# A two-pass transformer block: the second pass with stages at other steps, experts' units alternating between engines, and maxima handed over in two sets

## The diff under test

The stages begin at other steps. The layer norm and the mean squares of the first stage become a stage of their own (`norm`), for sample b + 2, in steps 13 to 15, with a loop of one round more; the rest of the first stage moves from steps 5 to 10 to steps 1 to 7, and makes k before v. The reciprocals of the softmax sums move from steps 4 to 8 to steps 7 to 9. Relays are one chunk in each of steps 12 to 14 and 0 to 4. Chunk 6 of the scores joins step 5. The maxima go over in two sets of four chunks with one semaphore each; the second set's transfers, and the load of x2, come after the restack in SyncE's order. An experts' unit n is now done in step n; even units are added by VectorE (experts 0, 1, 4, 5), odd ones scaled by ScalarE. The final sums are done in steps 12 to 15 of the same round, and x1 is read again into the buffer of the softmax sums (`l_t`) rather than into `hn`. The down product goes to the buffer `o_p` rather than `t_p`.

```diff
-SCORES_AT = [[0], [1], [2], [3], [4], [5], [6, 7]] + [[] for _ in range(9)]
+SCORES_AT = [[0], [1], [2], [3], [4], [5, 6], [7]] + [[] for _ in range(9)]
-RELAY_AT = {0: (2, 6), 1: (6, 10), 2: (10, 13), 3: (13, 16), ROUND - 1: (0, 2)}
-INVERSE_AT = (4, 5, 5, 6, 6, 7, 8, 8)
+RELAY_AT = (12, 13, 14, 0, 1, 2, 3, 4)
+INVERSE_AT = (7, 7, 7, 8, 8, 8, 9, 9)
-EXPERTS_AT = [[]] + [[n] for n in range(2)] + [[2, 3]] + [[n] for n in range(4, ROUND)]
-VALUES_AT = (4, 5, 7, 8)
+VALUES_AT = (3, 4, 5, 6)
+ADDED_AT = [[], [0]] + [[s] if s % 2 == 0 else [] for s in range(2, ROUND)]
+SCALED_AT = [[], [], [1]] + [[s] if s % 2 else [] for s in range(3, ROUND)]
...
+def five_stages(eng, a_round):
+    for b in range(-2, B + 2):
+        a_round(b, *(0 <= b + n < B for n in (2, 1, 0, -1, -2)))
...
+            def maxima_in(b, h):
+                sp.wait_ge(max_t_done.sem, max_t_done.at(b, h + 1))
+                for quad in range(4):
+                    cols = slice(GC * quad, GC * (quad + 1))
+                    sp.dma_start(q_fin[T_ROW:T_ROW + ROWS[1] + 1:ROWS[1], 4 * h:4 * h + 4, :].bitcast(F32)
+                                 .rearrange("u i (j n) -> u (i j) n", n=P)[:, :, cols],
+                                 max_rows[1 - h][cols, :]).then_inc(max_in[h].sem, 16)
...
+            def a_round(b, norm, first, attention, output, experts):
+                if experts and b >= 3:
+                    store(b - 3)
                 if output:
                     # wait for the outputs, then eight moves of o_raw to o_t and l_t
...
+                if first:
+                    sp.wait_ge(xf_biased.sem, xf_biased.at(b + 1, 1))
+                    sp.dma_start(xf_d[bass.ds(b + 1, 1)].rearrange("b (j p) d -> p (b j) d", p=P), xf[:, :, :]) \
+                        .then_inc(xf_out.sem, 16)
+                if attention:
+                    maxima_in(b, 0)
+                if first:
+                    if attention:
+                        sp.wait_ge(q_relaid.sem, q_relaid.at(b, CH))
+                        sp.wait_ge(k_relaid.sem, k_relaid.at(b, CH))
+                    restack(b + 1, q_stage, Q_PARTS, q_p, q_hi, q_lo, q_stacked)
+                    restack(b + 1, k_stage, K_PARTS, k_p, k_hi, k_lo, k_stacked)
+                if attention:
+                    maxima_in(b, 1)
                 if output:
                     sp.wait_ge(xf_out.sem, xf_out.at(b - 1, 16))
                     if experts:
                         sp.wait_ge(acc_done.sem, acc_done.at(b - 2, 2 * NT))
                     sp.dma_start(x2[:, :, :], xf_d[bass.ds(b - 1, 1)]...)
+                if norm:
+                    # x1 and the shift and scale rows of b + 2
...
                 if experts:
+                    # the gate row; after o_norm of b - 1, x1 of b - 2 into x1_tail (l_t)
...
             def scores_t(b, i):
+                if i % 4 == 0:
+                    pe.wait_ge(max_in[i // 4].sem, max_in[i // 4].at(b, 16 * 4))
                 if i == 0:
-                    pe.wait_ge(max_in.sem, max_in.at(b, 16 * 8))
                     pe.wait_ge(max_done.sem, max_done.at(b, 2 * CH))
...
             def experts_part(b, n, part):
-                pair, j = n // NT, n % NT
+                pair, j = n // CH * 2 + n % 2, n % CH // 2
...
+            def combine(b, j):        # GpSimd, steps 12 to 15: + acc, * gate_bc, + x1_tail
```

More of the change, by code:

```diff
@@ L56 @@
 CH, GC = 8, 32
-SCORES_AT = [[0], [1], [2], [3], [4], [5], [6, 7]] + [[] for _ in range(9)]
+SCORES_AT = [[0], [1], [2], [3], [4], [5, 6], [7]] + [[] for _ in range(9)]
 TRANSPOSED_FROM = 8
-RELAY_AT = {0: (2, 6), 1: (6, 10), 2: (10, 13), 3: (13, 16), ROUND - 1: (0, 2)}
-INVERSE_AT = (4, 5, 5, 6, 6, 7, 8, 8)
+RELAY_AT = (12, 13, 14, 0, 1, 2, 3, 4)
+VALUES_AT = (3, 4, 5, 6)
+INVERSE_AT = (7, 7, 7, 8, 8, 8, 9, 9)
 KEEP_AT = (10, 12, 14, 15)
-EXPERTS_AT = [[]] + [[n] for n in range(2)] + [[2, 3]] + [[n] for n in range(4, ROUND)]
 H2_AT = (15, 15, 15)
-VALUES_AT = (4, 5, 7, 8)
+ADDED_AT = [[], [0]] + [[s] if s % 2 == 0 else [] for s in range(2, ROUND)]
+SCALED_AT = [[], [], [1]] + [[s] if s % 2 else [] for s in range(3, ROUND)]
+SUMS_AT = [[] for _ in range(ROUND)]
+for _j in range(NT):
+    SUMS_AT[max(2 * _j + 1, 2)] += [_j]
+    SUMS_AT[CH + 2 * _j + 1] += [NT + 2 * _j, NT + 2 * _j + 1]
 ROWS = (0, P // 2)
@@ L776, in pass_two @@
     l_t = shared[:, 6 * S:8 * S].rearrange("p (c t) -> p c t", c=ND)
+    x1_tail = l_t.rearrange("p c t -> p (c t)").rearrange("p (j d) -> p j d", j=NT)
     o_p = [sb(f"o2_{p}", [P, ND, S], F32R) for p in ("hi", "lo")]
+    dn_p = [w[:, 0, :] for w in o_p]
     x2 = sb("x2", [P, NT, D])
@@ L794, in pass_two @@
     x1_loaded, x2_loaded = signal("x1_loaded", 32), signal("x2_loaded", 16)
-    gate_loaded, tail_loaded = signal("gate_loaded", 16), signal("tail_loaded", 16)
+    tail_loaded = signal("tail_loaded", 32)
     xf_out, out_done = signal("xf_out", 16), signal("out_done", 16)
     q_stacked, k_stacked = signal("q_stacked", 16 * 2 * PRODUCTS), signal("k_stacked", 16 * 2 * PRODUCTS)
-    max_in = signal("max2_in", 16 * 8)
+    max_in = [signal(f"max2_in{h}", 16 * 4) for h in range(2)]
     o_moved = signal("o2_moved", 128)
@@ L888, in a_round @@
                         .then_inc(x2_loaded.sem, 16)
[L889 to L907, removed]
+                if norm:
+                    sp.wait_ge(xf_out.sem, xf_out.at(b + 1, 16))
+                    sp.dma_start(xf[:, :, :], x1_d[bass.ds(b + 2, 1)].rearrange("b (j p) d -> p (b j) d", p=P)) \
+                        .then_inc(x1_loaded.sem, 16)
+                    sp.dma_start(mod_bc[:, :, :],
+                                 mod_d[bass.ds(b + 2, 1), 3:5].rearrange("b k d -> (b k) d").partition_broadcast(P)) \
+                        .then_inc(x1_loaded.sem, 16)
@@ L908, in a_round @@
                 if experts:
[L909 to L911 removed]
+                    sp.dma_start(gate_bc[:, :], mod_d[bass.ds(b - 2, 1), 5].partition_broadcast(P)) \
                         .then_inc(tail_loaded.sem, 16)
[L914 to L915 removed]
@@ L916, in _ @@
-            sp.dma_start(out[bass.ds(B - 1, 1)].rearrange("b (j p) d -> p (b j) d", p=P), res[:, :, :]) \
-                .then_inc(out_done.sem, 16)
+                    if output:
+                        sp.wait_ge(o_norm.sem, o_norm.at(b - 1, ND))
+                    sp.dma_start(x1_tail, x1_d[bass.ds(b - 2, 1)].rearrange("b (j p) d -> p (b j) d", p=P)) \
+                        .then_inc(tail_loaded.sem, 16)
+            five_stages(sp, a_round)
+            store(B - 1)
             sp.wait_ge(out_done.sem, 16 * B)
@@ L1024, in gates_step, with experts_unit @@
                                       ALU.mult).then_inc(gate_done.sem, 1)
-            def experts_unit(b, s):
-                pair, j = s // NT, s % NT
-                if s == 0:
+            def experts_unit(b, n):
+                half, j = n // CH, n % CH // 2
+                if n == 0:
                     dve.wait_ge(gate_done.sem, gate_done.at(b, 1))
[L1030 to L1041, removed]
+                dve.wait_ge(moe_done.sem, moe_done.at(b, n + 1))
+                if half == 0:
+                    dve.wait_ge(summed.sem, summed.at(b - 1, j + 1))
+                for k in range(2):
+                    e = 4 * half + k
+                    if e:
+                        dve.wait_ge(acc_done.sem, acc_done.at(b, n + 1 if k else 2 * (j + 1)))
+                    dve.scalar_tensor_tensor(acc[:, j, :], ps[:, MOE_BANK, k * D:(k + 1) * D], gate[:, j, e:e + 1],
+                                             acc[:, j, :] if e else x2[:, j, :], ALU.mult, ALU.add) \
+                        .then_inc(acc_done.sem, 1)
             def maxima(b, i):
@@ L1046, in maxima, with maxima_by_row @@
                     dve.wait_ge(score_done.sem, score_done.at(b, 2 * i + u + 1))
-                    dve.tensor_reduce(neg_max[:, u, 4 * i:4 * i + 4],
+                    dve.tensor_reduce(neg_max[:, i // 4, 16 * u + 4 * (i % 4):16 * u + 4 * (i % 4) + 4],
                                       ps[:, S_BANK + u, :].rearrange("p (k n) -> p k n", k=4), AX.X, ALU.max,
                                       negate=True).then_inc(max_done.sem, 1)
[L1051 to L1056, removed]
+            def maxima_by_row(b, h):
+                if h == 0:
+                    dve.wait_ge(pv_done.sem, pv_done.at(b - 1, CH))
+                dve.wait_ge(max_done.sem, max_done.at(b, CH * (h + 1)))
+                dve.transpose(max_rows[1 - h][:, :], neg_max[:, h, :]).then_inc(max_t_done.sem, 1)
             def values(b, n):
@@ L1073, in keep_outputs, with a_round @@
                     .then_inc(o_kept.sem, 1)
-            def a_round(b, first, attention, output, experts):
+            def a_round(b, norm, first, attention, output, experts):
                 for s in range(ROUND):
@@ L1079, in a_round @@
                             maxima(b, i)
-                        if SCORES_AT[s] and SCORES_AT[s][-1] == CH - 1:
```

(91 more changed lines are left out.)

196 lines of the change are left out of this document (74 added, 122 removed).

## The program it belongs to

```python
def _L0_ffn_ref(x, gamma1, Wq, bq, Wdown, bdown, Wup, bup, Wo, bo, gamma2, Wg, bg, We):
    h = _rmsnorm(x, gamma1)
    q = (h @ Wq + bq).reshape(b, t, H, HD)                 # H = HD = 16
    kv = ((h @ Wdown + bdown) @ Wup + bup).reshape(b, t, H, 2 * HD)
    k, v = jnp.split(kv, 2, axis=-1)
    att = jnp.einsum('bthd,btgd->bthg', q, k) / np.sqrt(HD).astype(np.float32)
    att = jax.nn.softmax(att, axis=-1)
    out = jnp.einsum('bthg,btgd->bthd', att, v).reshape(b, t, D)
    x = x + (out @ Wo + bo)
    h2 = _rmsnorm(x, gamma2)
    gate = jax.nn.softmax(h2 @ Wg + bg, axis=-1)
    combined = jnp.einsum('btd,edf,bte->btf', h2, We, gate)   # 8 experts, all of them
    return x + combined

x = x + ga * _L0_attn_ref(h, ...)            # pass one, leaves x1
h = _layernorm(x, axis=-1) * (1 + cb) + sb   # pass two
x = x + gb * _L0_ffn_ref(h, ...)
```

## Baseline

| what | value |
|---|---|
| median of three runs | 2601.04 us |
| the profiled execution | 2598.44 us |
| its span in the trace | 2596.6 us |
| mean granted TensorE clock | 0.849 |
| TensorE matmuls busy | 2156.1 us, 83% |
| VectorE busy | 1571.3 us, 61% |
| ScalarE busy | 1112.6 us, 43% |
| GpSimd busy | 715.9 us, 28% |

### Its profile

How to read it: one execution, slowest core, us unless ns; L and a number is a source line. 1 busy time by engine, 2 the same in 40 slices (tenths; PEclk the granted TensorE clock), 3 DMA queues, 4 the chain that set the end, 5 groups by cost and what they waited for, 6 DMA issues and landing times.

```text
span 2596.6 us, 38570 instructions
## 1 busy us (share of the span) xinstructions
PE 2156.1 (83%) x14332; PEld 1472.2 (57%) x14332; DVE 1571.3 (61%) x3271; ACT 1112.6 (43%) x2194; POOL 715.9 (28%) x716
## 2 busy tenths in 40 slices
PE   3799999999999999991266888888988888988986
PEld 2556666666666666650244665566655666655654
DVE  5557777766776666655345666555666556666552
ACT  0344444444444444440234444454444454344432
POOL 2112222222222222211001233333233333233345
PEclk8789999999999999995666877888777888777888
DMA  2455555555455555543565445666445666446611
GB/s 54 59 84 92 93 92 93 92 87 90 86 87 92 88 86 86 74 76 70 81 94 88 62 89 92 104 103 96 76 86 99 104 94 99 75 88 103 92 44 35
DMA packets 207819, 219.85 MB, mean 85 GB/s; under 512 B 40760, under 2 KB 147640, under 8 KB 207632
## 3 DMA queue, kind: packets, MB, share of 16 engines
q1 hardware_dynamic: 198672, 208.47, 49.6%
q10 hardware_dynamic: 8960, 8.91, 1.3%
HBM read 56.25 MB, written 25.26 MB: 31 GB/s over the span
## 4 chain that ended last, share of the span: by engine, by line
PE 18%; DVE 11%; issue 10%; ACT 5%; POOL 4%; SPq 3%; DMA 2%; POOLq 0%; ACTq 0%; DVEq 0%
PE ps L1464 8%; PE ps L86 4%; DVE neg_max L1047 4%; PE ps L1337 3%; SPq L900 3%; POOL o_lo L1301 1%; POOL res L1249 1%; DMA q_fin<-probs 1%; ACT probs L1163 1%; PE ps L1352 1%; ACT v_q L1141 1%; DVE xf L953 1%; ACT hn L1111 1%; DVE acc L1039 1%; DVE hn L940 1%
## 5 line engine op out<-in xcount | busy, mean ns | idle before, releaser
L341 DVE TENSOR_REDUCE neg_max<-ps 128x1 f32<-128x512 f32 (+3 forms) x704 | 441.6, 632 | 329.4 <-PE ps L474 325.3
L413 ACT ACTIVATE probs<-ps 128x512 f32<-128x512 f32 (+1 forms) x704 | 387.7, 559 | 531.0 <-PE ps L474 516.8
L474 PE MATMUL ps<-mask_b,ident_b 128*128 128x128 bf16 (+2 forms) x1408 | 370.1, 263 | 0.0
L486 PE MATMUL ps<-k_st,q_st 96*128 96x512 f32 (+3 forms) x1024 | 339.9, 385 | 20.2 <-DMA k_st<-e_hi 11.3
L499 PE MATMUL ps<-q_st,k_st 97*128 97x512 f32 (+3 forms) x1024 | 351.0, 394 | 4.1 <-DMA q_st<-neg_max_t 3.1
L1337 PE MATMUL ps<-k_fin,q_fin 56*128 56x128 f32 x1024 | 143.7, 372 | 152.0 <-DVE neg_max L1047 87.9
L1464 PE MATMUL ps<-we_hi,h_hi 128*128 128x512 f32 x512 | 262.8, 513 | 6.1 <-DVE acc L1039 5.8
L486 PEld LDWEIGHTS ps<-k_st,q_st 96*128 96x128 f32 x1024 | 184.0, 203 | 123.5 <-DVE neg_max L341 70.2
L1464 PE MATMUL ps<-we_hi,h_lo 128*128 128x512 f32 x512 | 245.1, 479 | 0.0
L1047 DVE TENSOR_REDUCE neg_max<-ps 128x4 fp32r<-128x512 f32 x256 | 162.8, 678 | 131.8 <-PE ps L1337 131.8
L1464 PE MATMUL ps<-we_lo,h_hi 128*128 128x512 f32 x512 | 238.8, 466 | 0.0
(11 more groups left out here) (193 smaller groups left out, 4217.2 us busy)
## 6 DMA issues: line engine op xcount, KB each, us to landing
q_st<-e_hi SPq DMA_DIRECT2D x128, 128.0 KB, 4.4
k_st<-e_hi SPq DMA_DIRECT2D x128, 128.0 KB, 5.6
q_stage<-q_hi SPq DMA_DIRECT2D x64, 256.0 KB, 7.6
k_stage<-t_hi SPq DMA_DIRECT2D x64, 256.0 KB, 11.9
shared<-shared SPq DMA_DIRECT2D x128, 128.0 KB, 3.5
x_in<-in_L_attn_x_dram ACTq DMA_DIRECT2D x16, 512.0 KB, 4.0
k_st<-e_lo SPq DMA_DIRECT2D x64, 128.0 KB, 5.0
q_st<-e_lo SPq DMA_DIRECT2D x64, 128.0 KB, 5.4
```

What stands on the lines that cost most here:

```text
L341: dve.tensor_reduce(neg_max[:, width - 1, 4 * g + h:4 * g + h + heads], ps[:, S_BANK + s % 2, 0:heads * width * P] .rearrange("p (h n) -> ...
L413: act.activation(probs[:, first:first + heads * width * P], ps[:, ST_BANK + n % 2, 0:heads * width * P], ACT.Exp, scale=SCALE) \
L474: return pe.matmul(dst.rearrange("p (h n) -> p h n", h=heads)[:, :, first:first + P], ident_b[:, :], mask_b[:, which:which + 1, :].broadca ...
L486: pe.matmul(dst[:, k * n:(k + 1) * n], q_st[0:KS_ROWS, 4 * g + h + k, qb * P:n], k_st[0:KS_ROWS, 4 * g + h + k, 0:n], start=k == 0, stop=F ...
```

## Forecast, written ahead of the run

TensorE, starved by VectorE among the scores, was taken as the loss in a 78.8 us round (floor 54). Reliefs of 12 us, less the queue's price, leave 72.5: 6.3 us in 15 rounds, 95 us, hence 2505 us, range 2415 to 2600.

## Measured

Run time went down by 2.3%.

| | before | after |
|---|---|---|
| median | 2597.22 us (4 runs) | 2537.06 us (4 runs) |
| ratio to before, 95% interval | | 0.977 (0.9751 to 0.979) |
| profiled execution's span | 2596.6 us | 2543.2 us |
| mean granted TensorE clock | 0.849 | 0.878 |
| first scores to first transposed scores ("early part") | 41.7 us | 35.7 us |

The account below looks back on a forecast made before the run.

Parts of the forecast that it names:

- the relief among the scores: Steps with scores: norm and six reciprocals leave VectorE's crowded part, half the maxima go earlier; 12 us off a round.
- the price in the queue: SyncE's transfers: second maxima and x2 stand behind the restack's 24 us, so a round takes 72.5 us, a gain of 6.3.
- the norm's new place would be free: Last steps of a round: some 6 us of norm move to where VectorE has half its time free.
- TensorE was starved among the scores: Steps with scores, 1904 to 1908: VectorE busy 3.86 of 4 us, TensorE 0.53, at a granted clock of 0.50.
- the second maxima and x2 would wait behind the restack: Queue: restack starts some 16 us into the round, ends at about 42; maxima and x2 need some 6 us more.
- the two reliefs: Steps with scores: norm and reciprocals out, maxima three steps earlier for one half, part of half-clock work faster; 12 us a round.
- the last steps have VectorE free for the norm: Late in the round, 1956 to 1960: TensorE full at 1.00, VectorE with half its time free for the norm's 6 us.
- The ends of the pipeline: Start and end of pass two: one more round costs about 5 us, sums inside the last round give as much back.
- The feared way to the other side: Steps 11 to 15: queue holds x2 and second maxima 8 us, TensorE at 1.2 GHz; round 81, kernel 2635 us; slower 0.16.

## Review

### Why the prediction was right, and which of its steps missed

The forecast was 2505 us in a range of 2415 to 2600; 2537.06 us was measured, faster by 2.3%, with a chance of 0.77 given to faster. The direction was right, and so were the relief among the scores and the price in the queue; that the norm's new place would be free was not. Of the gain forecast, 95 us, 60 came. Two of its terms were too large, one for the gain and one for what the queue takes back, and they offset each other in part.

**The main cause.** From the first scores of a round to its first transposed scores ("the early part") a round in the middle of pass two takes 6.0 us less, 35.7 us after 41.7. Of that, 2.6 us are given back in the rest of the round ("the late part"), 39.4 us after 36.8. Two parts of the change shorten the early part. The layer norm taken out of it: with the norm put back there, the changed kernel's early part was 4.2 us longer. The maxima handed over in two sets: alone in the kernel before, this shortened the early part by 2.1 us. The two figures come from different kernels, and together are near the 6.0 us. Each was also a gain for the kernel before by itself: the norm alone, with its loads kept ahead of the restack, gave 2559.16 us (40.6 us less), and the two sets alone gave 2548.12 us (50.6 us less, against 2598.69 us in its own runs). That is 91 us if they add, which no run tried; the change gave 60. What holds it back is SyncE's order of transfers: with the second maxima and the load of x2 put ahead of the k half of the restack, and nothing else, the changed kernel takes 2489.73 us, 47.3 us less.

The norm's move, a gain in the kernel before, was none in the changed kernel. With the norm and its loads moved back among the scores it took 2495.54 us, 41.5 us less. With maxima and x2 ahead of the k half as well it took 2500.84 us, against 2489.73 with the late norm, so 11 us are left for the norm's move once these transfers are in time.

**That TensorE was starved among the scores, by VectorE's work, and ran there at 1.2 GHz for part of the time: right.** In one round each, the early part had a mean granted clock of 0.68 before and 0.88 after, with 34 matmuls more. TensorE's wait on the maxima fell from 68.1 to 9.6 us, in 1000 us of the trace. The norm moved alone shortened the early part by 5.3 us, from 41.7 to 36.4 us.

**That the second maxima and x2 would wait behind the restack: right, though it cost less.** The forecast had the restack start 16 us after the round's first scores, and maxima and x2 landing at 42 + 6 = 48 us. In the round read it started at 24.4 us, as SyncE waits for the high part of q (58.0 us in 13 waits), and the second maxima landed at 1931.56, which is 54 us after 1877.49. So the start was 8 us late, and the transfers took 30 us where 32 were forecast. In the forecast the queue took 5.7 us off a gain of 12. Measured, the order costs 3.9 us a round (75.1 to 71.2 us). The Trainium skill, "DMA: Bandwidth & Descriptors", section "Queues, rings and completion order", says that each SDMA engine consumes the descriptors of a ring in order; by that rule the trace agrees, with 18.4 us from issue to landing for four small transfers behind the restack.

**That the two reliefs would take 12 us from a round: missed, in size.** The early part gave 6.0 us, and with maxima and x2 ahead of the k half of the restack the whole round was 7.3 us shorter than before (78.5 to 71.2). The faster clock was counted on top as if TensorE had nothing new to do there, but 30 products of 512 columns moved into this part as well, an estimated 6 to 7 us, as 12 such, the v products, moved 2.4 to 2.9 us between the parts. These twelve put back in the late part, in the changed kernel with the norm among the scores, left its time at 2491.18 against 2495.54 us, so their place costs nothing in total; it only hides what the other parts of the change gained in the early part.

**That the last steps have VectorE free for the norm: missed.** Busy half of the time is not free. In steps 13 to 15 the norm stands ahead of the low parts that the next round's first products need. ScalarE comes to its exponentials only behind these, and TensorE waits for the exponentials at the end of the round, 42.0 us in 13 rounds; with the norm put back among the scores this wait was 0.9 us. That run had an early part longer by 4.2 us and a late part shorter by 8.1 us, of which 3.3 are the wait for maxima and x2 and 4.7 the norm with its loads. In the kernel before, the norm alone in the last steps cost the late part 1.9 us (36.8 to 38.7). So the sum "6 us out of the crowded part, nothing into the other" should have been 4 to 5 us out and 2 to 5 us in.

**The ends of the pipeline: half right.** The extra round delays the first scores by 6.6 us, 5 were forecast. Behind the start of the last transposed scores nothing was given back (119.8 and 120.0 us). But the last round's early part fell from 36.1 to 24.7 us, which the forecast did not have; no run tells which part of the change does it.

In all, the forecast took 6.3 us a round over 15 rounds; measured are 3.4 us over the ten in the middle, and 60.2 us from the first scores to the last transposed ones. Fifteen rounds of 3.4 us would be 51: the two ends of the pipeline brought the kernel nearer to the forecast than its steady round did.

**The feared way to the other side** was a queue that holds x2 and the maxima back so far that TensorE falls to 1.2 GHz in the late part. That mechanism is there (0.64 in the 4 us of the stall, 0.51 in the 4 us behind it), at a smaller size. With other transfers it was large: where the norm alone was moved and its loads stood behind the restack, TensorE was busy 0.84 of 8 us, ran at a granted clock of 0.50 (1.2 GHz) for 16 us from there, and the kernel took 2711.01 us, against 2559.16 us with these loads ahead of the restack.

Open: the reciprocals put back in steps 4 to 8 made the changed kernel faster, 2520.22 us. The wait for the second maxima fell with it, so the queue would explain it, but no run had reciprocals back and the maxima in time. The norm's own loads still stand behind the restack in the kernel of 2489.73 us, with 16.8 us from issue to landing in its chain; a late norm with all loads in time was not tried there. And the changed kernel with the norm back among the scores gains over 100 us, of which the two sets of maxima give 50.6 alone; how the rest divides among the earlier first stage, the relays, the experts' order and the final sums was not tried.

### What to carry to other kernels

Where one engine issues all transfers, write down for each what lies ahead of it in the queue and when that ends: five transfers moved in front of half a restack were worth 47 us, and in the kernel before two loads behind it, not ahead of it, cost 152. An engine that is half busy in a stretch isn't free there: ask what waits behind the moved work in its program order. And when a change moves many things at once, measure each alone in the old kernel and undone in the new one; the norm's place was worth 41 us in the one and, with its loads, minus 41 us in the other, and with two other transfers in time it was worth 11 us there.

### What the runs showed of the hardware

The same scaling of the norm, four instructions of 128x256 with two inputs in SBUF, takes twice as long in its late place. The group over 1400 to 2200, first in the changed kernel, then with the norm in steps 4 to 6 (count, busy us, mean ns, idle):

```profile
L964 DVE SCALAR_TENSOR_TENSOR xf<-xf,rstd,mod_bc 128x256 f32<-128x256 f32 x44 | 37.8, 917 | 0.0
```

```profile
L964 DVE SCALAR_TENSOR_TENSOR xf<-xf,rstd,mod_bc 128x256 f32<-128x256 f32 x44 | 18.3, 477 | 0.0
```

What runs beside it in the late place is GpSimd's sums, some of them slower than the 0.73 us that they take elsewhere:

```profile
1944.85 0.69 DVE L1075 COPY shared<-ps 128x512 f32<-128x512 f32 x1
1945.45 1.00 DVE L1044 SCALAR_TENSOR_TENSOR acc<-ps,gate,acc 128x256 f32<-128x256 f32 x2
1946.36 3.61 DVE L964 SCALAR_TENSOR_TENSOR xf<-xf,rstd,mod_bc 128x256 f32<-128x256 f32 x4
```

```profile
1946.35 0.73 POOL L1258 TENSOR_TENSOR res<-res,acc 128x256 f32<-128x256 f32 x1
1947.17 0.80 POOL L1262 TENSOR_TENSOR res<-res,gate_bc 128x256 f32<-128x256 f32 x1
1948.05 0.78 POOL L1264 TENSOR_TENSOR res<-res,shared 128x256 f32<-128x256 f32 x1
1948.79 0.90 POOL L1258 TENSOR_TENSOR res<-res,acc 128x256 f32<-128x256 f32 x1
```

VectorE's sums with PSUM as an input kept their pace at the same time (0.50 us each). That makes 37.8 - 18.3 = 19.5 us in 11 rounds, 1.8 us a round, a part of the 4.7 us that the late place of the norm and of its loads costs. The centring, of the same shape, keeps 479 ns; GpSimd then works on 128x4 elements in the main. With the norm in steps 4 to 6, GpSimd has no instruction beside the scaling in the round looked at. And in the kernel before with the norm alone moved to its last steps, the same scaling took 948 ns in the median, with GpSimd's sums of 128x256 beside it, against 478 ns in its old place. The Trainium skill, "GPSIMD Engine Reference", section "Specifications", says that GpSimd's SBUF interfaces are shared with VectorE, with contention for VectorE's instructions that have two SBUF inputs; by that rule the trace agrees, 917 against 477 ns. No run took GpSimd's sums away and left the norm in its late place, so the cause is read from the overlap and not shown by an experiment.
